# Attention half-blocks on one core: three residual buffers, statistics joined by hand, the turned rows' loads moved to ACT, and three products of PE into an unread bank

## The chip, the cores and the metric

The kernel runs on one core of a Trainium2 chip. The metric is the device time of one execution in microseconds (us), smaller being better. PE is TensorE (matrix products and transposes), DVE is VectorE, ACT is ScalarE, POOL is GpSimd, SP is SyncE, which here only starts transfers.

## The reference

One transformer layer on `x` of 4 sequences x 2048 tokens x 256 channels, in float32:

```
x = x + layernorm(attn(layernorm(x), w_lin))
x = x + layernorm(ffn(layernorm(x), ...))

attn: w = softmax over 31 taps of (x @ w_lin.T), 16 heads
      out[t] = sum over s in t-30..t of w[t, s - t + 30] * x[s], per head of 16 channels
ffn:  shared = (silu(x @ gate.T) * (x @ up.T)) @ down.T * sigmoid(x @ shared_gate.T)
      routed = top 2 of 16 experts, each silu(g) * h and a product down, weighted
```

The attention is a causal window of 31 tokens, whose weights come from the token itself. The layernorm has no scale or offset: (x - mean) / sqrt(var + 1e-5).

## The kernel before, in words

The kernel has three stages, one after the other: `attention` (the change lies there alone), `route_and_share` with `experts`, and `shared_and_combine`. All engines leave a stage together.

`attention` does the sequences in two halves (h = 0, 1). In each half there are 16 *taps steps* and then 16 *products steps*, and each engine has its own list of what it does in step i, with offsets: `product_step(h, i)` of DVE does `masked(i+1)`, `divided(i-1)`, `moments3(i-2)`. The order of all is written out by hand in `flow` (L227 to L243): the last products steps of half 0 (13 to 22) alternate with the first taps steps of half 1.

**A taps step** takes two blocks of 64 rows: `moments` (DVE, `bn_stats` and `bn_aggr`, L425, L428), `scales1` (POOL, L348 to L353: variance + eps, to the power -1/2, times -mean), `normal` (ACT, L513), `turn_x` (PE transposes, L622), `high`/`low` (a split into two float32r parts), `taps` (PE, 12 products of 512 columns, L638), `spread`, `exps`, `turn_e` (L648) and `keep` (L529), which leave the window weights `probs`.

**A products step** n takes 256 tokens (two tiles t of 128):

- SP loads `xbd` (L273), `xr` (L279), and stores `x2` (L283).
- `masked` (DVE, L438): four multiplications of 512 columns, `probs` by a 0/1 mask, into `am[n % 2]`. Both inputs lie in SBUF.
- `products` (PE, L661): for each tile 32 small products, profiled as 64 (weights `am`, moving `xbd`), into bank pair `pso[n % 2]`.
- `divided` (DVE): for each tile a reciprocal (L449) and a multiplication (L452) out of the bank into `av`; then `bn_stats` (L460) and `bn_aggr` (L464) of both tiles.
- `scales23` (POOL, L348 to L353): one set of four small instructions for the statistics of two things at once, of `av` of step i-1 (columns 0, 1) and of `x2` of step i-3 (columns 2, 3).
- `centred` (ACT, L551): the first layernorm's result, in `av`. `residual` (POOL, L374): `x2 = av + xr`, two instructions.
- `moments3` (DVE, L470, L473): statistics of `x2`. `normal2` (ACT, L560): `yn`, the second layernorm.
- `turn_yn` (PE, L674), `turned_out` (ACT, L571: copies the turned rows out of the bank), `router` (PE, L683), `put_logits` (ACT, L545).

There are two `x2` buffers, so `residual(n)` waits until `normal2(n-2)` has read the buffer (`yn_ok` in L370 to L371). In step 8 of half 1 SP starts `load_turned` (L303 to L308): two transfers of 512 KB each, which the next stage needs.

Of the kernel before, what the change touches and what calls it, by code (L numbers as in the profile page):

```python
# [7 lines left out]
F32 = mybir.dt.float32  # L8
# [9 lines left out]
P = 128  # L18
# [4 lines left out]
J = 32  # L23
# [27 lines left out]
def build_program(nc, x, wd, gw, wsh, wdn, we, out):  # L51
# [7 lines left out]
    with ExitStack() as ctx:  # L59
# [7 lines left out]
        slots = sb("slots", [P, NT, TOPK], U32)  # L67
        share = sb("share", [P, NT, TOPK])
        shgate = sb("shgate", [P, NT])
        ids = sb("ids", [P, NBK], U32)  # L70
        block_expert = sb("block_expert", [1, NBK + 12], I32)
# [12 lines left out]
        attention(nc, x, wd, gw, wsh, wdn, split, raw, rows, sems, turned, sh, xn_d, yn_d, ynt_d, x2_d, ident, ones, neg_half, eps, logits, top, banks, pb)  # L84
# [82 lines left out]
def attention(nc, x, wd, gw, wsh, wdn, split, raw, rows, sems, turned, sh, xn_d, yn_d, ynt_d, x2_d, ident, ones, neg_half, eps, logits, top, banks, pb):  # L167
# [3 lines left out]
    with ExitStack() as ctx:  # L171
# [3 lines left out]
        def sem(name):  # L175
# [10 lines left out]
        mv = sb("mv", [P, 2, 2, 2])  # L186
# [6 lines left out]
        am = sb("am", [P, 2, NG, CB, 2, J])  # L193
# [4 lines left out]
        st2 = sb("st2", [P, 2, 2, 6])  # L198
        mv2 = sb("mv2", [P, 2, 4, 2])
# [3 lines left out]
        st3 = sb("st3", [P, 2, 2, 6])  # L203
# [8 lines left out]
        zero = sb("zero", [P, 4])  # L212
        names = """ve_passed sp_passed w_in0 w_in1 w_hi w_lo zeros consts ident_ok places_ok gw_in padded
            x_in0 x_in1 st_ok mv_ok var_ok dev_ok norm_ok xn_ok xn_out0 xn_out1
            psx_full xth_ok xtl_ok psl_full mx_ok sub_ok exp_ok pse_full probs_ok
            xs_in0 xs_in1 am_ok pso_full rs_ok av_ok st2_ok mv2_ok var2_ok dev2_ok norm2_ok
            z_ok xr_in0 xr_in1 x2_ok st3_ok mv3_ok yn_ok psy_full ynt_ok psg_full lg_ok
            x2_out0 x2_out1 yn_out0 yn_out1 ynt_out0 ynt_out1 ynt_first0 ynt_first1 g_in g_hi""".split()
# [3 lines left out]
        psx_pair, psl_pair, pse_pair = pb[0], (banks[:, 1:3], banks[:, 3:5]), banks[:, 5:7]  # L222
        pso, psy = (pb[0:2], pb[2:4]), (pb[7][:, 0:C], pb[7][:, C:2 * C])
# [27 lines left out]
        def _(sp):  # L251
# [42 lines left out]
            def product_step(h, i):  # L294
                at(h, i + 2, load_xs)
                at(h, i, load_xr)
                at(h, i - 2, store_x2)
                if h == 1 and i == 8:
                    sp.wait_ge(s["psl_full"], HALVES * NPR * 2 + 4)
                    for n in range(2):  # L300
                        sp.wait_ge(s[f"ynt_first{n}"], 32)
                    for n in range(2):
                        load_turned(sp, sems, turned[0], ynt_d, n)  # L303
            flow(taps_step, product_step)
            for q in range(2):
                for name in ("x2_out", "yn_out", "ynt_out"):
                    sp.wait_ge(s[f"{name}{q}"], HALVES * NCH * 8 - (32 if name == "ynt_out" else 0))

        @block.gpsimd
        def _(po):  # L310
            nc.gpsimd.memset(av[0:J, 0, 0], 0.0).then_inc(s["zeros"], 1)
            nc.gpsimd.memset(zero[:], 0.0).then_inc(s["zeros"], 1)
            nc.gpsimd.memset(neg_half[:], -0.5).then_inc(s["consts"], 1)
            nc.gpsimd.memset(eps[:], EPS).then_inc(s["consts"], 1)
            nc.gpsimd.memset(ident[:], 0.0).then_inc(s["consts"], 1)
            po.wait_ge(s["zeros"], 2)
            po.wait_ge(s["consts"], 3)
# [3 lines left out]
            def places(i):  # L321
# [24 lines left out]
            def scales(n, q, mv_, rstd_, shift_, k, lo, hi):  # L346
                w = hi - lo
# [1204 lines left out]
```

## Time and profile before

| | us |
|---|---|
| median of 3 runs | 1018.85 (1018.03 to 1019.79) |
| the profiled execution | 1019.79 |
| its span, first to last instruction | 1018.1 |
| end of the attention stage in it | 384 |
| busy PE / DVE / ACT / POOL over the span | 911.0 / 825.2 / 526.8 / 559.0 |
| mean granted clock of TensorE | 0.952 of 2.4 GHz |

A row of the timeline reads: start in us from the span's start, duration in us, engine, line, operation, output<-input, partitions x elements, how many instructions are merged in the row, and in brackets how long the engine sat idle before and what ended that. A row of several instructions lasts from the start of the first to the end of the last; neighbouring instructions of an engine overlap a little. SPq and ACTq are the queues on which SP and ACT issue transfers. Steps are read off DVE's masked rows: `masked(n)` of half h has number n.

### The profile page before, as it was taken

The numbers are of one execution on the slowest core, as the hardware profiler recorded it, in microseconds if no ns is written. First come the engines' busy times: TensorE is split into PE (matmuls) and PEld (weight loads), VectorE is DVE, ScalarE is ACT, GpSimd is POOL, SyncE is SP. The second block draws the span as 40 slices with busy tenths as digits, with TensorE's granted clock in tenths as the row PEclk, the third lists the DMA queues.
The fourth block names the chain that finished last, engine by engine and source line by source line (L and its number), as shares of the span: only waits on it lengthen the run. The fifth ranks groups of instructions, "written<-read, shape, count | busy, mean of one in ns | idle before, by whom it ended". The sixth has DMA issues, their size and how long they took to land.

```text
span 1018.1 us, 26583 instructions
## 1 busy us (share of the span) xinstructions
PE 911.0 (89%) x9256; PEld 811.4 (80%) x9256; DVE 825.2 (81%) x2054; ACT 526.8 (52%) x1213; POOL 559.0 (55%) x812
## 2 busy tenths in 40 slices
PE   4997688899767867889999899999999999999995
PEld 3886577788656756778888799999999888888884
DVE  4997999789798967877775588888888679888888
ACT  4893345788234544444444555555555455555552
POOL 3551565622155440058775566666664488786774
PEclk9998898899878879999999999999999999999997
DMA  5632688743268741122230565565567646655654
GB/s 172 191 105 60 178 235 251 232 132 105 69 182 254 221 162 63 52 86 81 69 123 22 115 181 177 174 185 178 172 180 154 195 145 218 212 189 177 196 167 155
DMA packets 155809, 158.16 MB, mean 155 GB/s; under 512 B 52528, under 2 KB 135600, under 8 KB 155696
## 3 DMA queue, kind: packets, MB, share of 16 engines
q1 hardware_dynamic: 120240, 97.19, 31.4%
q0 software_dynamic: 13056, 35.67, 13.1%
q10 hardware_dynamic: 22400, 23.73, 7.5%
q8 instruction: 78, 1.28, 0.6%
q14 instruction: 35, 0.29, 0.1%
HBM read 91.90 MB, written 64.63 MB: 154 GB/s over the span
## 4 chain that ended last, share of the span: by engine, by line
PE 44%; DVE 12%; ACT 4%; issue 1%; DMA 1%; SPq 0%; DVEq 0%; POOL 0%; POOLq 0%; ACTq 0%
PE bank L782 14%; PE bank L1245 11%; PE bank L798 8%; PE bank L1261 5%; PE bank L1230 3%; DVE hf L762 2%; PE bank L1254 1%; PE bank L1131 1%; DVE cx L1491 1%; DVE cff L1443 1%; DVE cff L1448 1%; DVE hl L768 1%; DVE cst L1452 1%; ACT hh L745 1%; ACT cff L752 1%
## 5 line engine op out<-in xcount | busy, mean ns | idle before, releaser
L837 POOL DMA_INDIRECT xg<-yn_scratch,ids x144 | 138.1, 959 | 88.8 <-PE bank L1230 69.8
L1382 POOL DMA_INDIRECT cy<-expert_rows,slots x128 | 141.8, 1107 | 57.2 <-issue 37.0
L782 PE MATMUL bank<-yh,gh 128*128 128x512 f32 x352 | 141.4, 402 | 10.9 <-DVE hf L762 10.9
L782 PE MATMUL bank<-yh,gl 128*128 128x512 f32 x352 | 140.9, 400 | 0.0
L782 PE MATMUL bank<-yl,gh 128*128 128x512 f32 x352 | 140.0, 398 | 0.0
L745 ACT ACTIVATE hh<-hf 128x512 fp32r<-128x512 f32 x96 | 60.8, 633 | 148.0 <-DVE hf L762 148.0
L939 POOL TENSOR_SCALAR in_row<-col,row_f 128x128 fp32r<-128x128 bf16 x128 | 87.7, 701 | 79.1 <-DVE row_f L1053 50.1
L661 PE MATMUL bank<-xbd,am 128*32 128x80 f32 x4096 | 101.4, 263 | 26.4 <-issue 17.0
L661 PEld LDWEIGHTS bank<-xbd,am 128*32 128x32 f32 x4096 | 89.2, 127 | 35.2 <-issue 27.9
L798 PE MATMUL bank<-dh,hh 128*128 128x256 f32 x384 | 108.1, 287 | 2.7 <-DVE hh L768 2.4
L798 PE MATMUL bank<-dl,hh 128*128 128x256 f32 x384 | 106.0, 281 | 0.0
L1245 PE MATMUL bank<-eh,xh 128*128 x288 | 100.4, 349 | 3.1 <-DVE xl L1297 1.7
L762 DVE TENSOR_TENSOR hf<-sg,bank 128x512 f32<-128x512 f32 x96 | 65.7, 684 | 34.4 <-ACT sg L740 33.4
L798 PE MATMUL bank<-dh,hl 128*128 128x256 f32 x320 | 90.5, 283 | 0.0
L438 DVE TENSOR_TENSOR am<-probs,mask 128x512 f32<-128x512 f32 x128 | 80.1, 689 | 11.2 <-ACT probs L529 7.0
L740 ACT ACTIVATE sg<-bank 128x512 f32<-128x512 f32 x96 | 56.7, 591 | 57.9 <-PE bank L782 57.6
L782 PEld LDWEIGHTS bank<-yh,gh 128*128 128x128 f32 x352 | 67.0, 190 | 23.8 <-DVE hf L762 8.6
L374 POOL TENSOR_TENSOR x<-av,xr 128x256 f32<-128x256 f32 x64 | 46.5, 747 | 66.8 <-ACT yn L560 63.5
L348 POOL TENSOR_TENSOR rstd<-mv,eps 128x2 f32<-128x2 f32 (+1 forms) x68 | 14.1, 208 | 122.8 <-DVE mv L428 73.4
L1245 PE MATMUL bank<-el,xh 128*128 x288 | 81.5, 283 | 0.0
L1245 PE MATMUL bank<-eh,xl 128*128 x288 | 81.2, 282 | 0.0
L782 PEld LDWEIGHTS bank<-yh,gl 128*128 128x128 f32 x352 | 67.3, 191 | 15.8
(185 smaller groups left out, 2617.4 us busy)
## 6 DMA issues: line engine op xcount, KB each, us to landing
expert_rows<-yo SPq DMA_DIRECT2D x144, 128.0 KB
xbd<-xn_scratch SPq DMA_DIRECT2D x128, 72.0 KB, 2.6
xt<-x SPq DMA_DIRECT2D x32, 256.0 KB, 2.9
xn_scratch<-xn SPq DMA_DIRECT2D x64, 128.0 KB, 2.8
xr<-x SPq DMA_DIRECT2D x32, 256.0 KB, 4.2
x_scratch<-x SPq DMA_DIRECT2D x32, 256.0 KB, 4.5
yn_scratch<-yn ACTq DMA_DIRECT2D x32, 256.0 KB, 2.9
ynt_scratch<-ynt ACTq DMA_DIRECT2D x32, 256.0 KB, 3.0
```

What stands on the lines that cost most here:

```text
L438: nc.vector.tensor_tensor(am[:, q, g], probs[:, bass.ds(i * CB, CB), g, None, :].to_broadcast([P, CB, 2, J]), mask[:, None].to_broadcast([ ...
L661: ins = nc.tensor.matmul(pso[q][t][J * b:J * b + J, g * MW:(g + 1) * MW], am[:, q, g, e, side], xbd[:, q, e + side, :, g, :], start=(g == ...
L740: self.nc.scalar.activation(self.sg[0:f, k], self.pb[2 * k][0:f, :], ACT.Silu).then_inc(self.s["sg_ok"], 1)
L745: self.nc.scalar.activation(self.hh[0:f, g], self.hf[0:f, k], ACT.Copy).then_inc(self.s["hh_ok"], 1)
L762: self.nc.vector.tensor_tensor(self.hf[0:f, k], self.sg[0:f, k], up, ALU.mult).then_inc(self.s["hf_ok"], 1)
L782: ins = self.nc.tensor.matmul(self.pb[2 * k + half][:], w[:, c, col:col + P], y[:, n % 2, c, :], start=(j == 0), stop=(j == 5))
L798: ins = self.nc.tensor.matmul(o, a[:, g, t * P:(t + 1) * P], w[:, m, :], start=(m == 0 and t % 2 == 0 and j == 0), stop=(m == FT - 1 and j ...
L837: return nc.gpsimd.indirect_dma_start(out=to, out_offset=None, in_=yn_d.rearrange("n p c -> (n p) c"), in_offset=bass.IndirectOffsetOnAxis ...
L939: ins = nc.gpsimd.tensor_scalar(in_row[:, w], col[:, 0:P], row_f[:, k, t:t + 1], None, ALU.is_equal)
L1245: ins = nc.tensor.matmul(pg[r % 2][:, 0:2 * MF], a[:, r % 2, c * P:(c + 1) * P], w[:, bass.ds(e, 1), c * C:(c + 1) * C], start=(j == 0), s ...
L1261: ins = nc.tensor.matmul(py[r % 2][:, 0:C], a[:, r % 2], w[:, bass.ds(e, 1), 2 * C:3 * C], start=(j == 0), stop=(j == 2))
L1382: nc.gpsimd.indirect_dma_start(out=y[:, r, t, j], out_offset=None, in_=yg_d, in_offset=bass.IndirectOffsetOnAxis(ap=slots[:, 2 * unit + t, ...
```

## The change

- `x2` has three buffers (`x2[n % 3]`); the third and some small tables of the next stage share the area `later`. `residual(n)` now waits for `normal2(n-3)`.
- Every `bn_aggr` is gone. DVE's `joined` combines the even and odd halves that `bn_stats` leaves, for all tiles at once, with two instructions of 2 to 8 columns. POOL's `scales` has six instructions instead of four, one of them a `tensor_scalar`; it makes the variance from `joined`'s outputs. `joined23` stands between `divided` and `moments3`.
- `divided` takes one reciprocal over both tiles.
- `masked` walks `am` block by block instead of group by group; the size of each of the four instructions stays. The first half of `products` now waits for two of them at once, not for each in turn.
- ACT's products step begins with `turned_out(i-6)` (before: `turned_out(i-5)`, behind `normal2`), and `put_logits` follows `centred`.
- PE's products step is products tile 0, `router`, products tile 1, `turn_yn`, and then `keep_busy`: three products of 512 columns into bank 4, which nothing reads, in steps 0 to 11 of half 0 and 0 to 15 of half 1.
- `load_turned` moves from SP's step 8 to ACT's step 11 of half 1.

The core of the diff:

```diff
-        mv = sb("mv", [P, 2, 2, 2])
+        total = sb("total", [P, 2, 2, 2])
+        apart = sb("apart", [P, 2, 2])
+        spread_by = sb("spread_by", [P, 2, 2])
...
-        am = sb("am", [P, 2, NG, CB, 2, J])
+        am = sb("am", [P, 2, CB * NG, 2, J])
...
-        x2 = sb("x2", [P, 2, 2, C])
+        x2_two = sb("x2", [P, 2, 2, C])
+        x2 = (x2_two[:, 0], x2_two[:, 1], later.put("x2_third", [P, 2, C], F32, 0)[:])
...
-                if h == 1 and i == 8:
-                    sp.wait_ge(s["psl_full"], HALVES * NPR * 2 + 4)
-                    for n in range(2):
-                        sp.wait_ge(s[f"ynt_first{n}"], 32)
-                    for n in range(2):
-                        load_turned(sp, sems, turned[0], ynt_d, n)
...
-                nc.gpsimd.tensor_tensor(rstd_[:, q, lo:hi], mv_[:, q, lo:hi, 1], eps[:, 0:w], ALU.add).then_inc(s[f"var{k}_ok"], 1)
-                nc.gpsimd.tensor_tensor(shift_[:, q, lo:hi], zero[:, 0:w], mv_[:, q, lo:hi, 0], ALU.subtract).then_inc(s[f"var{k}_ok"], 1)
-                po.wait_ge(s[f"var{k}_ok"], n * 2 + 2)
-                nc.gpsimd.tensor_tensor(rstd_[:, q, lo:hi], rstd_[:, q, lo:hi], neg_half[:, 0:w], ALU.pow).then_inc(s[f"dev{k}_ok"], 1)
-                po.wait_ge(s[f"dev{k}_ok"], n + 1)
-                nc.gpsimd.tensor_tensor(shift_[:, q, lo:hi], shift_[:, q, lo:hi], rstd_[:, q, lo:hi], ALU.mult).then_inc(s[f"norm{k}_ok"], 1)
+                nc.gpsimd.tensor_tensor(apart_[:, q, part], apart_[:, q, part], apart_[:, q, part], ALU.mult).then_inc(s[f"var{k}_ok"], 1)
+                nc.gpsimd.tensor_scalar(by[:, q, part], total_[:, q, part, 1], -1.0 / 64, 4 * EPS, ALU.mult, ALU.add).then_inc(s[f"var{k}_ok"], 1)
+                po.wait_ge(s[f"var{k}_ok"], n * 3 + 2)
+                nc.gpsimd.tensor_tensor(by[:, q, part], by[:, q, part], apart_[:, q, part], ALU.add).then_inc(s[f"var{k}_ok"], 1)
+                po.wait_ge(s[f"var{k}_ok"], n * 3 + 3)
+                nc.gpsimd.tensor_tensor(by[:, q, part], by[:, q, part], neg_half[:, 0:hi - lo], ALU.pow).then_inc(s[f"dev{k}_ok"], 1)
+                po.wait_ge(s[f"dev{k}_ok"], n + 1)
+                nc.gpsimd.tensor_tensor(rstd_[:, q, part], by[:, q, part], by[:, q, part], ALU.add).then_inc(s[f"norm{k}_ok"], 1)
+                nc.gpsimd.tensor_tensor(shift_[:, q, part], total_[:, q, part, 0], by[:, q, part], ALU.mult).then_inc(s[f"norm{k}_ok"], 1)
...
-                if n > 1:
-                    po.wait_ge(s[f"x2_out{q}"], n // 2 * 16)
-                    po.wait_ge(s["yn_ok"], n * 2 + 2)
+                if n > 2:
+                    po.wait_ge(s[f"x2_out{n % 3}"], n // 3 * 16)
+                    po.wait_ge(s["yn_ok"], n * 2)
...
+            def joined(st_, total_, apart_, q, part, ok):
+                nc.vector.scalar_tensor_tensor(total_[:, q, part], st_[:, q, part, 1:3], -1.0, st_[:, q, part, 4:6],
+                                               ALU.mult, ALU.subtract).then_inc(s[ok], 1)
+                nc.vector.tensor_tensor(apart_[:, q, part], st_[:, q, part, 1], st_[:, q, part, 4], ALU.subtract).then_inc(s[ok], 1)
...
-                    nc.vector.reciprocal(rs[:, t].rearrange("p (k g) -> p g k", g=NG),
-                                         pv[:, :, SLOT_C:SLOT_C + HS]).then_inc(s["rs_ok"], 1)
+                nc.vector.reciprocal(rs[:].rearrange("p t (k g) -> p t g k", g=NG), den).then_inc(s["rs_ok"], 1)
...
             def product_step(h, i):
                 at(h, i + 1, masked)
                 at(h, i - 1, divided)
+                if 0 <= i - 1 < NCH + 2:
+                    joined23(h, i - 1)
                 at(h, i - 2, moments3)
...
             def product_step(h, i):
+                at(h, i - 6, turned_out)
+                at(h, i - 2, centred)
                 at(h, i - 6, put_logits)
-                at(h, i - 2, centred)
                 at(h, i - 4, normal2)
-                at(h, i - 5, turned_out)
+                at(h, i - 6, store_ynt)
                 at(h, i - 4, store_yn)
-                at(h, i - 5, store_ynt)
+                if h == 1 and i == NCH - 5:
+                    act.wait_ge(s["psl_full"], HALVES * NPR * 2 + 4)
+                    for n in range(2):
+                        act.wait_ge(s[f"ynt_first{n}"], 32)
+                    for n in range(2):
+                        load_turned(act, sems, turned[0], ynt_d, n)
...
+            def keep_busy(h, i):
+                if h == 0 and i == 0:
+                    pe.wait_ge(s["g_hi"], 7)
+                for _ in range(3):
+                    nc.tensor.matmul(pb[4][:], gh[:, 0, 0:P], gh[:, 0, 0:512], start=True, stop=True)
...
             def product_step(h, i):
+                at(h, i, lambda n: products(n, 0))
                 at(h, i - 6, router)
-                at(h, i, lambda n: products(n, 0))
+                at(h, i, lambda n: products(n, 1))
                 at(h, i - 5, turn_yn)
-                at(h, i, lambda n: products(n, 1))
+                if h == 0 and 0 <= i < NCH - 4 or h == 1 and 0 <= i < NCH:
+                    keep_busy(h, i)
```

How this moves instructions is shown at two places of a full products step of half 0.

POOL, one products step before (`residual`, then `scales23`):

```order
L374 TENSOR_TENSOR x<-av,xr 128x256 [waits yn_ok,z_ok,x2_out1,xr_in1]
L374 TENSOR_TENSOR x<-av,xr 128x256 [waits z_ok]
L348 TENSOR_TENSOR rstd<-mv,eps 128x4 [waits mv3_ok,mv2_ok]
L349 TENSOR_TENSOR shift<-zero,mv 128x4
L351 TENSOR_TENSOR rstd<-rstd,neg_half 128x4 [waits var2_ok]
L353 TENSOR_TENSOR shift<-shift,rstd 128x4 [waits dev2_ok]
```

and now:

```order
L377 TENSOR_TENSOR x_third<-av,xr 128x256 [waits yn_ok,z_ok,x2_out2,xr_in1]
L377 TENSOR_TENSOR x<-av,xr 128x256 [waits z_ok]
L348 TENSOR_TENSOR apart<-apart 128x4 [waits yn_ok,sum2_ok]
L349 TENSOR_SCALAR spread_by<-total 128x4
L351 TENSOR_TENSOR spread_by<-spread_by,apart 128x4 [waits var2_ok]
L353 TENSOR_TENSOR spread_by<-spread_by,neg_half 128x4 [waits var2_ok]
L355 TENSOR_TENSOR rstd<-spread_by 128x4 [waits dev2_ok]
L356 TENSOR_TENSOR shift<-total,spread_by 128x4
```

The set of small instructions has grown from four to six, with one more wait among them; `yn_ok` of L348 stands for a `normal2` of one step earlier.

ACT, one products step before, from `centred` on:

```order
L551 ACTIVATE av<-av,shift,rstd 128x256 [waits norm2_ok]
L551 ACTIVATE av<-av,shift,rstd 128x256
L560 ACTIVATE yn<-x,shift,rstd 128x256 [waits yn_out1,norm2_ok]
L560 ACTIVATE yn<-x,shift,rstd 128x256
L571 ACTIVATE ynt<-bank 128x256 [waits psy_full,ynt_out0,ynt_first0]
L571 ACTIVATE ynt<-bank 128x256 [waits psy_full]
L534 DMA yn_scratch<-yn 128x2x256 [waits yn_ok]
L538 DMA ynt_scratch<-ynt 128x2x256 [waits ynt_ok]
L545 ACTIVATE logits<-bank 128x18 [waits psg_full] x2
```

and now:

```order
L580 ACTIVATE ynt<-bank 128x256 [waits psy_full,ynt_out1,ynt_first1]
L580 ACTIVATE ynt<-bank 128x256 [waits psy_full]
L560 ACTIVATE av<-av,shift,rstd 128x256 [waits norm2_ok]
L560 ACTIVATE av<-av,shift,rstd 128x256
L554 ACTIVATE logits<-bank 128x18 [waits psg_full] x2
L569 ACTIVATE yn<-x,shift,rstd 128x256 [waits yn_out1,norm2_ok]
L569 ACTIVATE yn<-x,shift,rstd 128x256
L547 DMA ynt_scratch<-ynt 128x2x256 [waits ynt_ok]
L543 DMA yn_scratch<-yn 128x2x256 [waits yn_ok]
```

The copy of the turned rows now leads, and the logits are copied behind `centred`.

## Rows read from the trace of the kernel before

**Rows 1.** Timeline, one full products step of half 0: POOL and ACT.
```profile
127.55 0.20 POOL L348 TENSOR_TENSOR rstd<-mv,eps 128x4 f32<-128x4 f32 x1
127.70 0.20 POOL L349 TENSOR_TENSOR shift<-zero,mv 128x4 f32<-128x4 f32 x1
...
127.98 1.02 POOL L351 TENSOR_TENSOR rstd<-rstd,neg_half 128x4 f32<-128x4 f32 x1
...
129.07 0.54 POOL L353 TENSOR_TENSOR shift<-shift,rstd 128x4 f32<-128x4 f32 x1
...
129.65 1.09 ACT L551 ACTIVATE av<-av,shift,rstd 128x256 f32<-128x256 f32 x2 [1.75 <-POOL shift L353]
130.65 1.08 ACT L560 ACTIVATE yn<-x,shift,rstd 128x256 f32<-128x256 f32 x2
...
131.95 1.41 POOL L374 TENSOR_TENSOR x<-av,xr 128x256 f32<-128x256 f32 x2 [2.34 <-ACT yn L560]
...
133.32 0.20 POOL L348 TENSOR_TENSOR rstd<-mv,eps 128x4 f32<-128x4 f32 x1
```

**Rows 2.** Timeline of the same step: DVE.
```profile
131.31 0.25 DVE L449 RECIPROCAL rs<-bank 128x16 f32<-128x16 f32 x1
...
131.93 0.74 DVE L460 BATCH_NORM_STATS2 st<-av 128x6 f32<-128x256 f32 x2
...
132.59 0.41 DVE L464 BATCH_NORM_AGGREGATE mv<-st 128x2 f32<-128x6 f32 x2
132.93 0.89 DVE L470 BATCH_NORM_STATS2 st<-x 128x6 f32<-128x256 f32 x2
...
134.06 2.46 DVE L438 TENSOR_TENSOR am<-probs,mask 128x512 f32<-128x512 f32 x4
```

**Rows 3.** Timeline, a step early in half 0: residual of POOL beside masked of DVE.
```profile
104.80 2.99 DVE L438 TENSOR_TENSOR am<-probs,mask 128x512 f32<-128x512 f32 x4
...
106.29 2.08 POOL L374 TENSOR_TENSOR x<-av,xr 128x256 f32<-128x256 f32 x2 [0.78 <-ACT av L551]
```

**Rows 4.** Timeline of the full products step again: PE.
```profile
132.31 1.07 PE L683 MATMUL bank<-gws,ynt 128*128 128x18 f32 x8 [1.63 <-ACT ynt L571]
...
133.31 1.31 PE L661 MATMUL bank<-xbd,am 128*32 128x80 f32 x64
...
134.55 0.66 PE L674 MATMUL bank<-ident,yn 128*128 128x128 f32 x4
```

**Rows 5.** Chain of waits, third stage: products of 512 columns (start, us, what).
```profile
820.17 2.78 PE bank L782 x12
```

**Rows 6.** Timeline, a taps step of half 0 (PEld: PE's weight loads).
```profile
55.46 1.09 ACT L513 ACTIVATE xn<-xt,shift,rstd 128x256 f32<-128x256 f32 x2 [0.24 <-POOL shift L353]
...
58.53 0.86 PEld L648 LDWEIGHTS bank<-ident,ew 128*128 128x128 f32 x8 [0.33 <-ACT ew L523]
```

**Rows 7.** Timeline, last steps of half 1, without masked.
```profile
363.69 1.41 POOL L374 TENSOR_TENSOR x<-av,xr 128x256 f32<-128x256 f32 x2 [2.34 <-ACT yn L560]
...
369.12 1.41 POOL L374 TENSOR_TENSOR x<-av,xr 128x256 f32<-128x256 f32 x2 [2.34 <-ACT yn L560]
```

**Rows 8.** Timeline, half 1 around SP's loads of the turned rows.
```profile
317.30 2.22 SPq L833 DMA_DIRECT2D yt<-ynt_scratch  x2
...
322.40 2.46 DVE L438 TENSOR_TENSOR am<-probs,mask 128x512 f32<-128x512 f32 x4
...
329.47 1.01 PE L661 MATMUL bank<-xbd,am 128*32 128x80 f32 x20 [4.97 <-issue]
...
330.52 2.50 DVE L438 TENSOR_TENSOR am<-probs,mask 128x512 f32<-128x512 f32 x4 [2.27 <-PE bank L661]
...
337.70 2.53 DVE L438 TENSOR_TENSOR am<-probs,mask 128x512 f32<-128x512 f32 x4 [0.71 <-PE bank L661]
```

**Rows 9.** Windows: 326 to 328 us, inside PE's idle stretch.
```profile
core 0: us, PE busy (x) PEld busy (x) DVE busy (x) ACT busy (x) POOL busy (x), PEclk, DMA share, GB/s
...
326.00:328.00 2.00, 0.00 (x0) 0.00 (x0) 1.90 (x8) 0.36 (x2) 1.86 (x5) 0.73 1.15 278
```

More of the change, by code:

```diff
@@ L66, in build_program @@
         logits = sb("logits", [P, NT, GW])
[L67 to L71, printed above, removed]
+        later = Area(ctx, nc, "later", 2496)
+        slots = later.put("slots", [P, NT, TOPK], U32, 0)
+        share = later.put("share", [P, NT, TOPK], F32, 512)
+        shgate = later.put("shgate", [P, NT], F32, 1024)
+        ids = later.put("ids", [P, NBK], U32, 1280)
+        block_expert = later.put("block_expert", [1, NBK + 12], I32, 1856)
         banks = ctx.enter_context(nc.psum_tensor("bank", [P, 8, 512], F32))
@@ L83, in build_program @@
         sh = Shared(nc, sems, split, turned, ynt_d, shgate, pb)
-        attention(nc, x, wd, gw, wsh, wdn, split, raw, rows, sems, turned, sh, xn_d, yn_d, ynt_d, x2_d, ident, ones, neg_half, eps, logits, top, banks, pb)
+        attention(nc, x, wd, gw, wsh, wdn, split, raw, rows, sems, turned, sh, xn_d, yn_d, ynt_d, x2_d, ident, ones, neg_half, eps, logits, top, later, banks, pb)
         work = Area(ctx, nc, "work", 3 * 8192)
@@ L164, in skewed, with attention @@
         step(i, i % 2)
-def attention(nc, x, wd, gw, wsh, wdn, split, raw, rows, sems, turned, sh, xn_d, yn_d, ynt_d, x2_d, ident, ones, neg_half, eps, logits, top, banks, pb):
+def attention(nc, x, wd, gw, wsh, wdn, split, raw, rows, sems, turned, sh, xn_d, yn_d, ynt_d, x2_d, ident, ones, neg_half, eps, logits, top, later, banks, pb):
     x_blk = x.rearrange("(h u) (b j) c -> h (u b) j c", h=HALVES, j=J)
@@ L366, in residual @@
+                po.wait_ge(s["sum2_ok"], j * 2 + 2)
+                if h * NCH + i >= 4:
+                    po.wait_ge(s["yn_ok"], (h * NCH + i - 4) * 2 + 6)
+                scales(j, i % 2, total2, apart2, spread_by2, rstd2, shift2, 2, 0 if i < NCH else 2, 4 if i >= 2 else 2)
             def residual(n):
@@ L457, in divided @@
                 for t in range(2):
[L458 to L459 removed]
+                    ve.wait_ge(s["av_ok"], n * 2 + t + 5)
                     nc.vector.bn_stats(st2[:, q, t], av[:, q, t]).then_inc(s["st2_ok"], 1)
[L461 to L464 removed]
             def moments3(n):
[L467 removed]
+                ve.wait_ge(s["norm2_ok"], (n // NCH * (NCH + 2) + n % NCH + 1) * 2)
                 for t in range(2):
                     ve.wait_ge(s["x2_ok"], n * 2 + t + 5)
[L470 to L473 removed]
+                    nc.vector.bn_stats(st2[:, n % 2, 2 + t], x2[n % 3][:, t]).then_inc(s["st3_ok"], 1)
             def taps_step(h, i):
@@ L508, in normal @@
                 q = n % 2
[L509 removed]
+                act.wait_ge(s["norm_ok"], n * 2 + 2)
                 if n > 1:
```

101 lines of the change are left out of this document (47 added, 54 removed).

## The prediction

> **What bounds the kernel now.** I read the busy times first, then the timeline of one full products step, then the places where a products step is longer than the others, then the taps steps. The attention stage ends at 384 us of a span of 1018.1; nothing behind it is touched, and its end starts the next stage, so what the stage gains or loses is the kernel's gain or loss.
>
> In a full products step [rows 1, 2] two things are tight at once. First a ring through POOL and ACT: POOL's four small instructions (127.55 to 129.61), ACT's `centred` (129.65), `normal2` (130.65, over at 131.73), then `residual` (131.95, after an idle 2.34 that ended with `normal2`), and POOL's next small instruction at 133.32, the moment `residual` is over. 133.32 - 127.55 = **5.77 us** is the length of a step. `residual` stands behind `normal2` because of the two `x2` buffers. Second DVE: it is never idle by more than the 0.15 us by which `bn_stats` of `x2` takes 0.89 where that of `av` takes 0.74 [rows 2]. Masked takes 2.46 of its step. PE has room: router 1.00 (start to start), a tile's products 1.24, turn_yn 0.66, products again 1.31, together 4.2 of 5.77 [rows 4].
>
> **The change, part by part.** The sum is made against the profiled execution: 1019.79 us, 1.7 more than its span and 0.9 above the median of 1018.85. The result is then taken off the median.
>
> *The full products step.* The third buffer takes `normal2` out of the ring; `residual(n)` now waits only for `normal2(n-3)`, a step old. So does POOL's new wait for `yn_ok`. What is late next?
>
> DVE: from 5.77 take the wait 0.15, one reciprocal 0.25, two pairs of `bn_aggr` at 0.34 (132.59 to 132.93) = 0.68 [rows 2]. Add the two `joined` instructions. No row shows them; the nearest is a `bn_aggr` of 6 inputs, two of which take 0.41 with a wait between them. Bounds are 0.1 and 0.41; I take 0.15 as neither waits for the other, and 0.13 for the wait until the second `bn_stats` is through. The wider reciprocal adds at most another 0.25, and I count nothing, since 16 columns already cost little but the instruction. DVE would need **4.97**. Masked keeps four instructions of 512 columns with two float32 inputs, so I count its new order at nothing.
>
> PE: three products of 512 columns at 0.232 (twelve in 2.78) [rows 5] add 0.70, so 4.9. ACT has 1.09 + 1.08 and the two copies, under 4. Neither bounds.
>
> POOL: the ring is now `residual`, DVE's `joined`, POOL's six instructions, `centred`, `residual`. Where POOL and masked met, early in the half [rows 3], masked took 2.99 instead of 2.46, and `residual` 2.08 instead of 1.41. Each held the other up, and so did the last small instruction of rows 1, which took 0.54 beside masked while its neighbours took 0.20. Piece by piece:
>
> - from the start of `residual` to the point where a DVE instruction with two SBUF inputs gets through: the first instruction 0.68 (nearly half of 1.41), and 0.53 of the second (what masked lost in rows 3): 1.20. `joined` is such an instruction;
> - `joined` and the way to POOL: 0.32 (0.41 is the pair of `bn_aggr`, with a wait between);
> - six small instructions by the starts in rows 1: 0.15 + 0.28 + 0.28 + 1.09 + 0.15 and a last 0.20: 2.15. The `tensor_scalar` is in no row of this size; the like ones take 0.20, the dearest (the power) 1.02, and I take 0.20;
> - the last three of them lie beside masked and wait for the masked instruction in flight: 0.3 each (0.54 against 0.20) [rows 1], 0.90. Bounds 0 and 0.6 each, one masked instruction;
> - to ACT and back to POOL: 0.78, the idle time ahead of `residual` [rows 3].
>
> Together **5.35**. That is longer than DVE's 4.97, so POOL's ring bounds the step, and 0.42 a step is won of the 0.80 that DVE alone would give. Of masked(4) to masked(15) there are 11 such steps in each half: 22 x 0.42 = **-9.2**.
>
> The Trainium skill (SBUF — State Buffer, "SBUF: two separate sides") states a rule that speaks against this change: VectorE instructions with two SBUF inputs and GpSimd instructions that read SBUF share one port pair as an exclusive lock, and the loser waits for the whole instruction. By that rule `joined` waits for `residual` as above, and the step is 5.35; were `joined` exempt, it would lie between 4.97 and 5.35, and the sum up to 8.4 lower. The 2.99 and 2.08 of rows 3 agree with the rule for masked; no row has `joined`.
>
> *The first products of a half* wait for two masked instructions instead of one, 0.6 each half: **+1.2**.
>
> *Taps steps.* POOL's chain is 0.43 longer (one more 0.28 and one more 0.15), on the way of the statistics to `normal`. ACT already waits for it (0.24), and PE then for ACT's `exp` (0.33) [rows 6], as I read in about every third step. So about 5 of 16 steps get 0.43 longer, and the start of each half a little: 2.5 and 2.0, **+4.5**. From below 0, if the slack of the other steps takes it up; from above 16 x 0.43 = 6.9 a half.
>
> *Between the halves* POOL has three jobs a step: 2.15 + 1.41 + `scales1` (six smaller instructions, 1.8) = 5.4. The steps at the end of half 1 take 5.43 with two of them [rows 7], so here nothing is won. The logits now stand behind `centred`, and turn_yn and the first taps behind the logits: 1.09 + 0.26, say **+1.5**.
>
> *The end of half 1.* Steps without masked take 369.12 - 363.69 = 5.43, with the same wait of 2.34 [rows 7]. Without the locks the new ring takes 4.45: 4 x 0.98 = **-3.9**.
>
> *The moved loads.* SP's 1 MB at 317.30 went into a stretch in which the transfers were at their limit (share 1.15 [rows 9]). PE then stood 4.97 us with nothing to wait for but its own instructions, masked lost 2.27, and the steps 322.40 to 330.52 to 337.70 took 8.12 + 7.18 instead of 2 x 5.77 [rows 8]: 3.8 lost. ACT's step 11 issues them some three steps later, and nothing in the rows says that PE's next pause falls there again. I take **-3.8**; from the other side 0, if it does. On ACT they cost the issue, 2.22 on SP, of which ACT's own spare time covers most.
>
> Sum: -9.2 + 1.2 + 4.5 + 1.5 - 3.9 - 3.8 = **-9.7**, or 1010.1 for that execution and **1009.2** against the median.
>
> **The rivals.**
>
> *DVE bounds the step.* The waits beside masked cost nothing more, `joined` slips in between, and the step is 4.97: 22 x 0.38 = 8.4 more, 1001. For it: the waits sum up to only 0.9 + 0.3, and DVE's order could drift so that they miss. Against it: rows 3, and the two rings are tied to each other at `joined`.
>
> *Slower: POOL's six instructions.* Each of them is held up by masked, 1.55 in all instead of 0.90, or the `tensor_scalar` costs 0.85; the ring is 6.0: 22 x 0.23 = +5.1 in place of -9.2, sum +4.6, 1023.5. It decides from a ring of 5.79 on, where the sum is nothing. For it: two additional POOL instructions in each of 68 sets, in every stage. Against it: the small ones took 0.20 unless beside masked.
>
> *PE stands in the way.* With 4.9 of 5.35 it has 0.45 of spare time where it had 1.5. If the pause comes again (+3.8) and another one that was covered shows as well (up to 3.8), 1013 to 1017. For it: an idle PE put down to "issue" stands at 4.97 in rows 8, with the steps behind it long as well. Against it: the busy PE should keep the granted clock at the 2.4 GHz level, which was 0.73 of it in the stretch of rows 9.
>
> *The change does not do what it says*: `residual` might stay behind `normal2` through another wait. Its other waits (a load, a store three steps old) were not late in rows 1. I give it no chance of its own.
>
> **How the numbers follow.** About 0.2%, 2.0 us, is what a measurement can tell from no change. Forecast (POOL's ring, 1004 to 1016): 0.50, of which 0.02 within 0.2%. DVE bounds: 0.20, all faster. POOL slower: 0.16, of which 0.02 within. PE: 0.14, of which 0.08 faster and 0.06 within. Faster 0.48 + 0.20 + 0.08 = 0.76, same 0.10, slower 0.14. The range goes from 999 (the first rival, and less lost in the taps steps) to 1020 (the third, and a part of the slower case).
>
> **What would show it.** Right: full steps of about 5.35 between masked rows; `residual` ended by `centred` instead of `normal2`; POOL's last three small instructions at 0.4 to 0.6; no idle of 5 us on PE in half 1; the first masked of half 0 later by 2 to 3 us; last steps of about 4.5. Wrong: steps of 5.0 or of 5.8; POOL idle in them; a `tensor_scalar` far above 0.20; PE idle on "issue" in front of a late masked.

## The result, and the profile after

The changed kernel is 0.6% slower: 1023.47 us median (1021.27 to 1025.57) against 1018.76 for the kernel before in the same runs, ratio 1.0059 with a 95% interval of 1.0041 to 1.0078. Forecast were 1009.2 us and a range from 999 to 1020. The profiled execution has a span of 1020.8 us; busy PE / DVE / ACT / POOL are 923.9 / 822.1 / 527.3 / 601.7, so POOL has 43 us more than before.

The attention stage ends at 389.38 us instead of 384.33. Read off DVE's masked rows, and off the table load of ACT with which the next stage begins:

| us | forecast | before | after | difference |
|---|---|---|---|---|
| start to the first masked of half 0 | +2.5 | 88.98 | 92.62 | +3.6 |
| first masked to masked(5), both halves | +0.4 | 43.92 | 43.21 | -0.7 |
| a full step | -0.42 | 5.77 | 5.60 | -0.17 |
| masked(5) to (15), half 0 | -4.2 | 57.76 | 56.00 | -1.8 |
| masked(15) to the first masked of half 1 | +3.5 | 97.09 | 105.30 | **+8.2** |
| masked(5) to (15), half 1, where SP's loads were | -8.0 | 61.41 | 55.95 | -5.5 |
| masked(15) to the end of the stage | -3.9 | 35.17 | 36.30 | **+1.1** |

(The forecasts are the prediction's terms laid on these stretches: the 4.5 of taps steps are 2.5 and 2.0, and two of its 22 full steps, masked(4) to masked(5), lie in the second row, so 1.2 - 0.8 there.) The differences add up to 5.05. Behind the stage this execution is 2.3 faster than that of before; in the profiled runs below that part lies between 630.8 and 634.0 though its code is the same, and what moves it is not settled. So the stage is compared by its profile, and the whole by the medians.

A full step, from the timeline of the changed kernel (POOL, DVE, ACT), answering to [rows 1, 2]:

```profile
129.30 1.42 POOL L377 TENSOR_TENSOR x<-av,xr 128x256 f32<-128x256 f32 x2 [0.81 <-ACT av L560]
...
130.04 0.71 DVE L433 SCALAR_TENSOR_TENSOR total<-st 128x8 f32<-128x8 f32 x1
...
130.67 0.15 DVE L435 TENSOR_TENSOR apart<-st 128x4 f32<-128x4 f32 x1
...
130.90 0.20 POOL L348 TENSOR_TENSOR apart<-apart 128x4 f32<-128x4 f32 x1 [0.18 <-DVE apart L435]
131.18 0.19 POOL L349 TENSOR_SCALAR spread_by<-total 128x4 f32<-128x4 f32 x1
...
131.41 2.47 DVE L454 TENSOR_TENSOR am<-probs,mask 128x512 f32<-128x512 f32 x4
131.46 0.68 POOL L351 TENSOR_TENSOR spread_by<-spread_by,apart 128x4 f32<-128x4 f32 x1
...
132.22 1.34 POOL L353 TENSOR_TENSOR spread_by<-spread_by,neg_half 128x4 f32<-128x4 f32 x1
133.63 0.31 POOL L355 TENSOR_TENSOR rstd<-spread_by 128x4 f32<-128x4 f32 x1
...
133.90 0.20 POOL L356 TENSOR_TENSOR shift<-total,spread_by 128x4 f32<-128x4 f32 x1
134.12 1.09 ACT L560 ACTIVATE av<-av,shift,rstd 128x256 f32<-128x256 f32 x2 [1.89 <-POOL shift L356]
...
134.89 1.44 POOL L377 TENSOR_TENSOR x_third<-av,xr 128x256 f32<-128x256 f32 x2 [0.80 <-ACT av L560]
```

`residual` is now ended by `centred`, no longer by `normal2`. The ring is what the prediction drew: residual to POOL's first small instruction 1.60 (forecast 1.20 + 0.32), the six to `centred` 3.22 (2.15 + 0.90), and 0.77 back (0.78): 5.59 us instead of 5.35.

Between the halves, a step of the changed kernel (ACT, PE, DVE):

```profile
201.90 0.64 ACT L580 ACTIVATE ynt<-bank 128x256 f32<-128x256 f32 x2
...
202.59 1.07 PE L704 MATMUL bank<-gws,ynt 128*128 128x18 f32 x8 [0.56 <-ACT ynt L580]
...
203.69 0.26 ACT L554 ACTIVATE logits<-bank 128x18 f32<-128x18 f32 x2 [1.16 <-PE bank L704]
...
204.10 0.63 PE L695 MATMUL bank<-ident,yn 128*128 128x128 f32 x4 [0.44 <-ACT logits L554]
...
204.57 0.83 PE L637 MATMUL bank<-ident,xn 128*128 128x128 f32 x4
...
205.43 0.60 ACT L527 ACTIVATE xth<-bank 128x512 fp32r<-128x512 f32 x1 [0.50 <-PE bank L637]
...
206.13 0.69 DVE L420 TENSOR_TENSOR xtl<-bank,xth 128x512 fp32r<-128x512 f32 x1 [1.52 <-ACT xth L527]
```

Each row waits for the one above it, or stands behind it on its engine. `turned_out(n)` and `router(n)` stand in the same step now (before, the copy was made a step earlier), so the copy, the router, the logits, turn_yn, the turn of the next taps block, its split: all in one chain, with DVE's 1.52 at its end. Over eight transition steps (from the `bn_stats` of half 1's first taps step to that of its ninth) the changed kernel takes 47.94 us, that of before 41.35.

The end of the stage, from the same timeline (POOL, PE's first products for the next stage, ACT):

```profile
365.75 1.41 POOL L377 TENSOR_TENSOR x<-av,xr 128x256 f32<-128x256 f32 x2 [0.80 <-ACT av L560]
...
370.21 1.41 POOL L377 TENSOR_TENSOR x<-av,xr 128x256 f32<-128x256 f32 x2 [0.80 <-ACT av L560]
...
376.03 0.78 PE L805 MATMUL bank<-yh,gh 128*128 128x512 f32 x1
...
389.38 1.28 ACT L970 ACT_TABLE_LOAD   x1 [2.48 <-PEq L172]
```

The steps of `residual` are 4.46 as forecast (4.45, from 5.43 in [rows 7]). From masked(15) to the last `residual` it is 17.1 us where it was 20.0. But from the last `residual` to the end it is 19.2 where it was 15.2.

### The profile page after: what moved, and what is told of

It reads as the page before. It is cut to its first block, busy times and chain, and to the rows that moved or that the text cites. A ratio compares the mean times of both kernels' runs of the same rounds, so it can differ in the third digit from the quotient of the medians.

```text
span 1020.8 us, 26637 instructions
## 1 busy us (share of the span) xinstructions
PE 923.9 (91%) x9340; PEld 814.6 (80%) x9340; DVE 822.1 (81%) x1966; ACT 527.3 (52%) x1213; POOL 601.7 (59%) x947
## 4 chain that ended last, share of the span: by engine, by line
PE 53%; DVE 6%; ACT 1%; DMA 1%; issue 1%; DVEq 0%; POOL 0%; SPq 0%; POOLq 0%; ACTq 0%
PE bank L805 20%; PE bank L1268 11%; PE bank L821 11%; PE bank L1284 5%; PE bank L1253 3%; PE bank L1277 1%; PE bank L1154 1%; DVE hf L785 1%; DVE hl L791 1%; DMA first_stores<-ones 1%; ACT hh L768 1%; DVE cx L1514 0%; DVE el L1098 0%; DVE slot_f L1067 0%; DVE hot L1022 0%
## 5 line engine op out<-in xcount | busy, mean ns | idle before, releaser
L1405 POOL DMA_INDIRECT cy<-expert_rows,slots x128 | 139.6, 1091 | 56.1 <-issue 37.6
L676 PE MATMUL bank<-xbd,am 128*32 128x80 f32 x4096 | 90.5, 246 | 18.7 <-DVE av L467 6.0
L676 PEld LDWEIGHTS bank<-xbd,am 128*32 128x32 f32 x4096 | 79.7, 117 | 32.3 <-issue 23.1
L560 ACT ACTIVATE av<-av,shift,rstd 128x256 f32<-128x256 f32 x64 | 35.0, 594 | 93.4 <-POOL shift L356 93.3
L348 POOL TENSOR_TENSOR apart<-apart 128x2 f32<-128x2 f32 (+1 forms) x68 | 14.0, 207 | 115.2 <-DVE apart L435 115.2
```

Of the source, the lines that this page charges most:

```text
L676: ins = nc.tensor.matmul(pso[q][t][J * b:J * b + J, g * MW:(g + 1) * MW], am[:, q, e * NG + g, side], xbd[:, q, e + side, :, g, :], start= ...
L1405: nc.gpsimd.indirect_dma_start(out=y[:, r, t, j], out_offset=None, in_=yg_d, in_offset=bass.IndirectOffsetOnAxis(ap=slots[:, 2 * unit + t, ...
```

## The experiments

All times are medians of the runs on one chip beside the kernel before; not all rows ran on the same chip, so kernels are compared by their ratios. Stretches are those of the table above, "step" is the commonest length of a full step, and "eight" is the stretch of eight transition steps.

| kernel | first masked | step | between | eight | last | stage ends | time / before | ratio (95%) |
|---|---|---|---|---|---|---|---|---|
| before | 88.98 | 5.77 | 97.1 | 41.35 | 35.2 | 384.3 | | |
| after | 92.62 | 5.60 | 105.3 | 47.94 | 36.3 | 389.4 | 1023.5 / 1018.8 | 1.0059 (1.0041 to 1.0078) |
| e1 | 90.78 | 5.60 | 100.6 | 42.15 | 37.0 | 385.6 | 1020.3 / 1017.2 | 1.0040 (1.0021 to 1.0058) |
| e2 | 89.05 | 5.43 | 102.6 | 46.81 | 36.1 | 381.9 | 1017.8 / 1017.2 | 1.0010 (0.9988 to 1.0032) |
| e3 | 88.96 | 5.43 | 96.5 | 41.17 | 38.4 | 377.7 | 1011.5 / 1017.2 | 0.9957 (0.9939 to 0.9975) |
| e4 | 88.68 | 5.77 | 97.0 | 41.09 | 40.0 | 386.8 | 1016.8 / 1017.2 | 1.0005 (0.9984 to 1.0026) |
| e5 | 88.89 | 5.63 | 98.7 | 42.98 | 34.9 | 380.7 | 1013.2 / 1015.9 | 0.9960 (0.9938 to 0.9982) |
| e6 | 89.44 | 5.43 | 99.2 | 41.85 | 34.8 | 376.8 | 1011.5 / 1015.9 | 0.9938 (0.9915 to 0.9962) |
| e7 | 88.70 | 5.77 | 99.0 | 42.52 | 35.7 | 381.9 | 1016.3 / 1015.9 | 0.9992 (0.9975 to 1.0009) |
| e8 | 91.58 | 5.43 | 99.0 | 41.92 | 38.2 | 383.8 | 1017.2 / 1015.9 | 1.0007 (0.9983 to 1.0030) |
| e9 | 88.72 | 5.43 | 95.8 | 40.87 | 35.8 | 373.2 | 1010.3 / 1017.6 | 0.9925 (0.9900 to 0.9950) |
| e10 | 88.58 | 5.43 | 95.9 | 40.92 | 35.0 | 372.5 | 1009.4 / 1017.6 | 0.9926 (0.9902 to 0.9950) |
| e11 | 88.80 | 5.78 to 5.93 | 103.4 | 48.44 | 38.1 | 393.0 | 1026.5 / 1017.6 | 1.0088 (1.0064 to 1.0113) |
| e12 | 90.60 | 6.53 | 106.4 | 49.89 | 41.2 | 414.7 | 1049.5 / 1017.6 | 1.0311 (1.0287 to 1.0335) |

The column of eight sorts the kernels by their order alone: 40.87 to 42.98 with that of before, 46.81 to 49.89 with the new one. One execution's stretch between the halves has 2 to 3 us of its own (95.9 in e10, 99.2 in e6, which differ in the three products alone), so it is read by its large differences.

**e1, the order undone.**

```diff
-                at(h, i - 6, turned_out)
-                at(h, i - 2, centred)
                 at(h, i - 6, put_logits)
+                at(h, i - 2, centred)
                 at(h, i - 4, normal2)
-                at(h, i - 6, store_ynt)
+                at(h, i - 5, turned_out)
                 at(h, i - 4, store_yn)
+                at(h, i - 5, store_ynt)
...
+                at(h, i - 6, router)
                 at(h, i, lambda n: products(n, 0))
-                at(h, i - 6, router)
-                at(h, i, lambda n: products(n, 1))
                 at(h, i - 5, turn_yn)
+                at(h, i, lambda n: products(n, 1))
```

> The changed kernel with ACT's and PE's order of a products step as before (logits first, turned_out(i-5) behind normal2; router first), the rest of the change kept. Theory A, the order: in the changed kernel the copy of the turned rows and the router product of the same n stand in the same step, so that copy, router, logits, turn_yn and the first taps follow one another in one step wherever the step is short of other work. Then the stretch from masked(15) to the first masked of half 1 falls from 105.3 to about 99 us, that from masked(15) of half 1 to the next stage from 36.3 to about 31.5, and the whole from 1023.5 to about 1013. Theory B, the statistics: POOL's six instructions and DVE's joined make the steps between the halves long. Then both stretches stay within 1 us and the time within 2 of 1023.5.

The stretch of eight falls by 5.8 and that between the halves by 4.7: the order, not the statistics. The last stretch doesn't fall, against theory A as written, and the time only to 1020.3, not 1013.

**e2, the statistics undone.**

```diff
-                joined(st, total, apart, q, slice(0, 2), "sum_ok")
+                for u in range(2):
+                    wait_apart(ve, s["ve_passed"], s["st_ok"], n * 2 + u + 1)
+                    nc.vector.bn_aggr(mv[:, q, u], st[:, q, u]).then_inc(s["mv_ok"], 1)
...
-                nc.gpsimd.tensor_scalar(by[:, q, part], total_[:, q, part, 1], -1.0 / 64, 4 * EPS, ALU.mult, ALU.add).then_inc(s[f"var{k}_ok"], 1)
```

> The changed kernel with bn_aggr and the four small POOL instructions of before, the rest of the change kept. Theory B (the statistics make the steps between the halves long): the stretch from masked(15) to the first masked of half 1 falls from 105.3 to 98 or 99. Theory A (the order does): it falls by the taps steps' share alone, about 0.45 in every third of 16 steps, to about 103. Under both the first masked of half 0 is back at 89 to 90 (92.6 in the changed kernel), and a full step becomes DVE's 5.77 - 0.15 - 0.25 = 5.37 instead of 5.60, if joined's wait for residual is what made it 5.60; if POOL's wait beside masked did, it stays at 5.55 to 5.60. Time about 1013 under A with a step of 5.37.

The first masked is back, the eight steps stay at 46.81: what the statistics cost lies in the taps steps and in the full step, which falls to 5.43 (forecast 5.37).

**e3, both undone**: the edits of e1 and e2 together (third buffer, one reciprocal, loads on ACT and the three products kept).

> Both undone: order of ACT and PE, and the statistics, as before; third buffer, one reciprocal, the walk of masked, the three products and the moved loads are kept. Theory A: the savings add up, first masked of half 0 at 89 to 90, steps of about 5.37, between the halves about 97, last stretch about 31.5: 1003 to 1005. Theory B: no less than with the statistics alone undone.

The savings add up in the eight steps and in the full steps, and the kernel is faster than both. The time is 1011.5, not 1003 to 1005, and the last stretch is 38.4 instead of 31.5: two terms are still missing, the loads and the end.

The same place between the halves as above, in e3's timeline:

```profile
200.01 0.96 PE L695 MATMUL bank<-gws,ynt 128*128 128x18 f32 x8
...
201.01 0.26 ACT L545 ACTIVATE logits<-bank 128x18 f32<-128x18 f32 x2 [0.24 <-PE bank L695]
...
201.41 0.63 PE L686 MATMUL bank<-ident,yn 128*128 128x128 f32 x4 [0.44 <-ACT logits L545]
...
201.88 0.60 PE L628 MATMUL bank<-ident,xn 128*128 128x128 f32 x4
...
202.16 0.66 ACT L571 ACTIVATE ynt<-bank 128x256 f32<-128x256 f32 x2 [0.89 <-PE bank L686]
```

The router waits for nothing: its rows were copied the step before. The copy stands behind turn_yn, off the chain to the taps.

**e4, the loads moved, nothing else** (in the kernel before).

```diff
-                if h == 1 and i == 8:
-                    sp.wait_ge(s["psl_full"], HALVES * NPR * 2 + 4)
...
-                        load_turned(sp, sems, turned[0], ynt_d, n)
...
+                if h == 1 and i == NCH - 5:
+                    act.wait_ge(s["psl_full"], HALVES * NPR * 2 + 4)
...
+                        load_turned(act, sems, turned[0], ynt_d, n)
```

> The kernel before with one edit: the two loads of the turned rows go from SP's step 8 to ACT's step 11 of half 1. If the loads made PE's stall of 4.97 us, the three long steps of half 1 become 5.77 and the time falls by about 3.8, to 1015. If the stall is PE's own and only falls there, it comes again somewhere in half 1 and the time stays at 1018.8 within 1.

The long steps are gone and the time is the same. The timeline (ACTq, DVE, PE, POOL):

```profile
332.20 1.94 ACTq L833 DMA_DIRECT2D yt<-ynt_scratch  x2
...
339.25 2.46 DVE L432 TENSOR_TENSOR am<-probs,mask 128x512 f32<-128x512 f32 x4
...
341.01 2.36 PE L661 MATMUL bank<-xbd,am 128*32 128x80 f32 x64 [2.45 <-DMA xbd<-xn_scratch]
...
343.30 1.41 POOL L368 TENSOR_TENSOR x<-av,xr 128x256 f32<-128x256 f32 x2 [2.73 <-DMA x_scratch<-x]
```

and its windows of 335 to 345 us, with the columns of [rows 9]:

```profile
335.00:340.00 5.00, 3.48 (x76) 2.87 (x76) 4.76 (x16) 2.71 (x8) 2.73 (x5) 0.84 1.11 279
340.00:345.00 5.00, 3.98 (x88) 3.43 (x92) 4.51 (x13) 2.54 (x6) 2.24 (x5) 0.50 1.11 318
```

The 1 MB again meets full transfers (share 1.11), and what is late is now named: the load of `xbd`, for which PE waits, and the store of `x2`, for which `residual` waits. The last masked step is 7.53 and the last stretch 4.8 longer. The Trainium skill (DMA: Bandwidth & Descriptors, "Issuing engines are not separate DMA queues") states that transfers run on the same 16 DMA engines whichever engine issued them; the trace agrees, with a share of 1.11 behind ACT's issue where it was 1.15 behind SP's [rows 9].

**e5, the third buffer alone** (in the kernel before).

```diff
-                    po.wait_ge(s["yn_ok"], n * 2 + 2)
+                    po.wait_ge(s["yn_ok"], n * 2)
...
-                    nc.gpsimd.tensor_tensor(x2[:, q, t], av[:, q, t], xr[:, q, t], ALU.add).then_inc(s["x2_ok"], 1)
+                    nc.gpsimd.tensor_tensor(x2[n % 3][:, t], av[:, q, t], xr[:, q, t], ALU.add).then_inc(s["x2_ok"], 1)
```

> The kernel before with the third x2 buffer alone. My ring theory: with normal2 out of the ring the step is DVE's own 5.77 - 0.15 = 5.62, 22 x 0.15 = 3.3 less; the steps without masked at the end of half 1 fall from 5.43 to about 4.45, some 3 to 4 less; so the last stretch is about 31.5 instead of 35.2, and the time 7 us under that of before. If the end of the stage hangs on PE and ACT instead (the copy, router and logits of each step), the steps fall and the last stretch doesn't: 3 us under before.

The step is 5.63 (forecast 5.62) and DVE's own. From masked(15) to the last `residual` it is 15.6 instead of 20.0, the 4 us that were forecast, but from there to the end 19.3 instead of 15.2. Its windows (columns of [rows 9]) show why:

```profile
360.00:365.00 5.00, 3.17 (x16) 2.70 (x15) 2.53 (x7) 2.76 (x8) 3.94 (x10) 0.59 0.68 239
365.00:370.00 5.00, 4.56 (x17) 3.89 (x17) 4.86 (x5) 1.90 (x6) 0.91 (x3) 0.50 0.46 162
370.00:375.00 5.00, 4.56 (x19) 3.91 (x19) 4.83 (x6) 1.90 (x6) 0.00 (x0) 0.54 0.30 105
375.00:380.00 5.00, 4.56 (x30) 3.93 (x29) 1.00 (x1) 1.18 (x6) 0.00 (x0) 1.00 0.17 56
```

From 365 to the end PE is busy 4.56 of 5 us, two thirds of it with the granted clock at or near the lower level (0.50, 0.54); the second group of next-stage products takes 0.63 a product there, in the kernel before 0.40. By these windows PE sets the end, no longer the ring.

**e6, as e3 with the loads ahead of half 1's products.**

```diff
-                if h == 1 and i == NCH - 5:
+                if h == 1 and i == -1:
```

> Order and statistics as before (as in the third run), and ACT issues the two loads of the turned rows ahead of the products steps of half 1 (behind the last taps step), where the transfers idle (DMA share 0.01 at 262 to 266 us before), instead of step 11. Theory: 1 MB of loads among full products steps holds up the loads of xbd and the stores of x2 by about 5 us wherever it stands among them; at 266 us it collides with nothing. Then no step of half 1 is over 6.0, the last stretch falls from 38.4 to about 32, and the time is 5 to 6 under that run: about 1006. Rival: the loads delay the first steps of half 1 as much, and the time stays at 1011 to 1012.

The last stretch falls by 3.6 and no step is over 6.0, as the theory has it; but the stretch between the halves is 2.8 longer, and the time does not fall by the 5 to 6 us expected (ratio 0.9938 against e3's 0.9957, with overlapping intervals). The rival doesn't explain it either: the loads are issued at 264.66 and the first masked is at 265.62, so the longer stretch is over before they can delay anything in it; e10 has them too, and 95.9.

**e7, early loads alone** (in the kernel before; as e4, with another place).

```diff
-                if h == 1 and i == 8:
...
+                if h == 1 and i == -1:
```

> The kernel before with one edit: the two loads go from SP's step 8 of half 1 to ACT, ahead of the products steps of half 1. If the collision with other transfers costs the 3.8 us of the long steps, the time falls by 3 to 4 against before; if the loads cost as much at the start of the half, or another transfer stalls PE at steps 10 and 11 anyway, the time is the same.

The steps of 8.12 and 7.18 are gone and the stage ends 2.5 earlier in the profile, after a stretch between the halves that is 1.9 longer, again ahead of the loads. The medians are the same; by the interval early loads are worth between -2.5 and +0.9 us, and not the 3 to 4 that I expected.

**e8, POOL's six instructions without `joined`** (in e3).

```diff
+                nc.gpsimd.tensor_tensor(extra[:, 0, 0:w], mv_[:, q, lo:hi, 1], eps[:, 0:w], ALU.add).then_inc(s[f"var{k}_ok"], 1)
+                po.wait_ge(s[f"var{k}_ok"], n * 3 + 1)
...
+                nc.gpsimd.tensor_tensor(extra[:, 1, 0:w], rstd_[:, q, lo:hi], eps[:, 0:w], ALU.add)
```

> As the third run (order and statistics of before), with two more small POOL instructions in each set, one with a wait behind it: POOL's chain is as long as in the changed kernel, DVE has its bn_aggr and no joined. What they write is not used. If POOL's length costs the time of the taps steps and between the halves, the first masked of half 0 comes 1.5 to 2.5 later (90.5 to 91.5 instead of 89.0) and the stretch between the halves grows from 96.5 to 98.5 or more; a full step stays at 5.43 if joined, and not POOL's length, made it 5.60. Time 4 to 5 above the third run. If joined (with its wait for both bn_stats) made the loss, nothing moves by more than 0.5.

As expected: 2.6 in half 0, 2.5 between the halves, a full step unchanged at 5.43. The two instructions cost 5.1 in taps steps (forecast 4.5), which the time bears out (1.0007 against e3's 0.9957), and nothing in a full step; there it is `joined` that makes 5.60 of 5.43.

**e9, as e6, with the three products in steps 16 to 19 of half 1 too.**

```diff
-                if h == 0 and 0 <= i < NCH - 4 or h == 1 and 0 <= i < NCH:
+                if h == 0 and 0 <= i < NCH - 4 or h == 1 and 0 <= i < NCH + 4:
```

> As the run with order and statistics of before and early loads, and PE does its three products into the unread bank in steps 16 to 19 of half 1 too. In that run the granted clock is at its lower level from 360 to 370 us, after PE was busy only 2.5 to 3.2 of 5 us, and PE is then busy 4.56 of 5 us with products of 0.63 instead of 0.40 us. If the level of the clock sets the end of the stage, 12 such products, two routers at 1.7 to 1.9 instead of 1.0 and two turns at 1.09 instead of 0.63 give back some 4 us: last stretch about 31 instead of 34.8, time about 1007. If the chain through ACT's copies and logits sets it, 0 to 1.

The clock is at the upper level from 365 us on, but the three products take 1.63 at the lower one before that, and the last stretch is not shorter.

**e10, as e6, without any of the three products.**

```diff
-                if h == 0 and 0 <= i < NCH - 4 or h == 1 and 0 <= i < NCH:
-                    keep_busy(h, i)
```

> The same run without any of the three products into the unread bank. If DVE bounds its steps of 5.43, the granted clock of the products steps falls (from 1.00 to some 0.8 to 0.9) and the steps and the time stay as they are, 1011 to 1012. If the clock counts, through PE's wait for masked and DVE's wait for PE, steps grow beyond 5.6 and the time by 3 or more.

Here the granted clock of half 1's full steps (290 to 340 us) is 0.90 where e6 has 1.00; that of half 0's (110 to 165) is 0.94 in both. The steps stay at 5.43, and the time is 1009.4. The three products buy nothing here.

**e11, the order alone**: e1's diff the other way round, in the kernel before.

> The kernel before with the changed order alone: ACT's step begins with turned_out(i-6), the logits behind centred, and PE's products tile 0, router, products tile 1, turn_yn. Theory A (copy and router of the same n in the same step make a chain): full steps stay at 5.77, the stretch between the halves grows from 97.1 to 102 or 103, and the last stretch of the stage by up to 2; time 5 to 7 above before. Rival (the order costs only together with POOL's longer sets): the stretch grows by less than 2, and the time stays within 2.

The eight steps grow by 7.1, the stretch between the halves by 6.3, the last one by 2.9, the time by 0.88%: as A says, and a little more, since the full steps grow to 5.93 as well (with two buffers `normal2` is in the ring, and the logits now stand ahead of it).

**e12, `joined` behind the `bn_stats` of x2** (in the changed kernel).

```diff
+                at(h, i - 2, moments3)
                 if 0 <= i - 1 < NCH + 2:
                     joined23(h, i - 1)
-                at(h, i - 2, moments3)
```

> The changed kernel with one swap on DVE: joined behind the bn_stats of x2 instead of ahead of it, so that it no longer meets residual. Ring theory (POOL's ring through joined sets 5.60): joined takes 0.16 instead of 0.71, but the ring waits for residual's second instruction and its bn_stats; from the start of residual to POOL's first small instruction 2.0 to 2.2 instead of 1.60, and the step grows to 6.0 to 6.2. DVE theory (what joined loses beside residual is what bounds): the step falls to 5.05 to 5.2.

Its timeline (POOL, DVE):

```profile
131.03 1.41 POOL L377 TENSOR_TENSOR x<-av,xr 128x256 f32<-128x256 f32 x2 [0.80 <-ACT av L560]
...
132.81 0.15 DVE L433 SCALAR_TENSOR_TENSOR total<-st 128x8 f32<-128x8 f32 x1
...
133.12 0.58 POOL L348 TENSOR_TENSOR apart<-apart 128x4 f32<-128x4 f32 x1 [0.68 <-DVE apart L435]
...
137.56 1.43 POOL L377 TENSOR_TENSOR x_third<-av,xr 128x256 f32<-128x256 f32 x2 [0.81 <-ACT av L560]
```

Apart from `residual`, `joined` takes 0.15 instead of 0.71. But POOL starts 2.09 after `residual` instead of 1.60, then meets masked from its first small instruction on (0.58), and the step is 6.53: the ring theory, with 0.3 more than it expected.

## Why the prediction was wrong

Three terms missed by about 5 us each: the stretch between the halves, the end of half 1, and the 22 full steps together.

**The step that failed outright** is "Between the halves ... say +1.5" for the new order: that stretch grew by 8.2 where 3.5 was forecast. I saw that turn_yn and the taps stand behind the logits, and priced one wait for `centred`. The loss is that copy and router of one n moved into the same step, which closes a chain through ACT and PE. The eight steps cost 6.6 more, of which POOL's longer sets are 0.7 (e8 against e3); that the order is the rest is shown three ways: put on the kernel before (e11, +7.1), taken off the changed one (e1, -5.8), and taken off e2 (e3, -5.6). These runs move the whole order at once; that the copy and the router are the link in it, and not the logits behind `centred`, is read from the rows (in e3 the router waits for nothing) and not tested by itself. In a full step with three buffers nothing of it shows (5.60 in e1 too).

**The end of half 1, -3.9, came as +1.1.** The term took the ring's steps for the stage's end. The ring did get faster, if by three steps and not four: 2.8 of the 3.9 up to the last `residual`, in e5 4.4. But behind the last `residual` PE sets the end, by the windows of e5 and not by a run that isolates it: 4.0 more here and 4.1 in e5, there largely at the lower level of the clock. The new order alone lengthens the last stretch of the kernel before by 2.9 (e11), but taking it off the changed kernel gave nothing back (e1, 37.0): there two of the last `residual` wait 1.94 and 3.29 instead of 0.80, so what the order costs at this end of the changed kernel stays open. Which of PE's clock and its chain through ACT weighs more in the changed kernel is not settled: e9 raised the one and won nothing.

**The moved loads, -3.8**: that the long steps would go was right (3.7 gained in the changed kernel). There each `residual` behind the loads, issued at 341.74, still waits just 0.80 for `centred`, so the pause did not fall again before the last `residual`. But this was a choice with no row for it: in the kernel before, the same move is worth nothing that was measured (e4, 1.0005), as the pause fell at the last masked, and with the old order in the changed kernel a `residual` behind the loads waits up to 3.3 (e1, e8) or 2.6 (e3).

**The full step, -0.42, is -0.17.** The mechanism was right: POOL's ring, through `joined`, bounds, and `joined` takes 0.71 beside `residual` where it takes 0.15 apart from it (e12). The Trainium skill (SBUF — State Buffer, "SBUF: two separate sides") states that a VectorE instruction with two SBUF inputs and a GpSimd instruction that reads SBUF share a port pair as an exclusive lock; the trace agrees, with 0.71 against 0.15. Mis-sized were the six instructions, 3.22 for 3.05: the third and the fourth were held up beside masked (0.68 for 0.20, 1.34 for 1.02) and the last two hardly (0.31, 0.20), where the last three were forecast at 0.3 each, and the second started 0.28 behind the first instead of 0.15. The first part took 1.60 for 1.52. And the comparison missed a point: DVE without `joined`, but with `bn_aggr`, does 5.43 (e3). `joined` saves DVE time on paper and costs it 0.17 a step.

**Taps steps, +4.5**, were right in kind and size (5.1 in e8). **The first products, +1.2**, came as about +0.4: masked(0) to masked(4) is 0.6 longer in half 0 and 0.2 shorter in half 1. (The -0.7 of the table includes the step to masked(5), 6.15 before and 5.6 after.)

By the medians the statistics weigh no less than the order: undoing them brings 1.0059 down to 1.0010 (e2), undoing the order to 1.0040 (e1), and undoing both to 0.9957 (e3).

The slower rival had the right sign for another reason (a ring of 6.0; it was 5.60). None of the three described the chain.

## What to carry to other kernels

When an instruction moves by a step in a hand-written order, write down who produces and who consumes in that same step, and follow that chain through the stretches where steps are short of cover (between halves, at the end), as a full step hides it. An instruction that saves time on one engine is priced by the ring it joins: two small statistics instructions beside another engine's pass over SBUF cost more than the two pairs they replaced. The best version here, e10 at 0.9926 of before (e9, with more of the three products, has 0.9925), keeps the third buffer, one reciprocal and the walk of masked, loads the turned rows early, and leaves out the new order, `joined` and the three products.

## What was unexpected of the hardware

POOL's `tensor_scalar` of four columns takes 0.19, no more than its neighbours. DVE's instruction held by `residual` counts as busy for the whole 0.71, so a DVE busy 24.7 of 25 us was partly waiting. PE in full steps kept a granted clock of 0.90 to 0.94 without the three products, and the step did not notice.
